# A four-layer graph network: marked adjacency plans in layer 0, bf16 counts and three-part rows in layer 1

**Trace summary.** One profiled execution on the slowest core, in us unless ns is written; L12 is line 12 of the kernel. 1 busy time (PEld: TensorE's weight loads), 2 busy tenths in 40 slices (PEclk: granted clock), 3 DMA queues, 4 the chain that ended last, 5 costly groups with the idle time before them and its releaser, 6 DMA issues. The chain is left out here.

```text
span 3551.3 us, 54356 instructions
## 1 busy us (share of the span) xinstructions
PE 2695.2 (76%) x11696; PEld 1462.8 (41%) x11697; DVE 1679.5 (47%) x4386; ACT 940.0 (26%) x1995; POOL 1222.5 (34%) x1194
## 2 busy tenths in 40 slices
PE   5999766666649999997869999989935983554440
PEld 2444211221128888886323333338833221222220
DVE  3444466666660000002138888851164766544437
ACT  1222245544421111000225555543311001111111
POOL 0000266666620000000137777730012502777760
PEclk9999866767669999999989999999977995555555
DMA  4343544444444333442368999950004643333331
GB/s 149 156 166 160 190 150 161 152 150 146 153 135 151 111 130 112 151 159 80 121 207 262 263 263 263 263 150 0 0 3 119 181 113 93 95 97 100 100 86 38
DMA packets 211694, 495.33 MB, mean 139 GB/s; under 512 B 52956, under 2 KB 92899, under 8 KB 204916
## 3 DMA queue, kind: packets, MB, share of 16 engines
q0 software_dynamic: 69056, 205.60, 19.8%
q1 hardware_dynamic: 131284, 225.38, 19.7%
q10 hardware_dynamic: 11104, 61.94, 4.3%
HBM read 373.05 MB, written 119.73 MB: 139 GB/s over the span
## 5 line engine op out<-in xcount | busy, mean ns | idle before, releaser
L1155 PE MATMUL l_summed<-acc,l_counts 128*128 128x256 f32 x2500 | 553.4, 380 | 33.1 <-DMA l_counts<-adjacency_table 33.1
L1155 PEld LDWEIGHTS l_summed<-acc,l_counts 128*128 128x128 f32 x2500 | 472.3, 190 | 96.1 <-DMA l_counts<-adjacency_table 33.5
L1396 POOL DMA_INDIRECT l2e_from_src<-message_src_table,src x392 | 376.7, 961 | 277.1 <-POOLq L1392 104.9
L773 POOL DMA_INDIRECT l_ring<-relation_table,src_type x392 | 384.7, 981 | 208.5 <-ACT l_rows L802 130.6
L1570 PE MATMUL l2e_edge_sum<-l2e_w_mix,l2e_mix 128*128 128x512 f32 x776 | 360.2, 607 | 26.5 <-DMA l2e_w_mix<-message_dst_table 26.5
L389 PE MATMUL rel_pair<-rel_weights,rel_x_t 128*128 128x512 f32 x832 | 359.8, 596 | 21.9 <-DMA rel_x_t<-in_x_t 21.9
L2255 POOL DMA_INDIRECT l3a_near_ring<-attention_table,src x196 | 211.5, 1079 | 330.7 <-PE l3a_bank L2415 179.6
L1405 ACT ACTIVATE l2e_hidden<-l2e_hidden 128x512 f32<-128x512 f32 x392 | 242.1, 630 | 250.1 <-DVE l2e_hidden L1476 248.3
L1476 DVE TENSOR_TENSOR l2e_hidden<-l2e_edge_sum,l2e_from_src 128x512 f32<-128x512 f32 x392 | 255.7, 686 | 9.5 <-PE l2e_edge_sum L1570 3.7
L389 PEld LDWEIGHTS rel_pair<-rel_weights,rel_x_t 128*128 128x128 f32 x832 | 158.9, 191 | 222.1 <-issue 222.1
L1267 POOL MEMSET acc<- 128x13312 f32 x1 | 11.2, 11192 | 684.8 <-POOLq L611 684.8
(11 more groups left out here) (373 smaller groups left out, 3617.0 us busy)
## 6 DMA issues: line engine op xcount, KB each, us to landing
l_counts<-adjacency_table SPq DMA_DIRECT2D x250, 320.0 KB, 5.1
relation_table<-acc ACTq DMA_DIRECT2D x26, 2048.0 KB, 6.4
adjacency_table<-l_counts SPq DMA_DIRECT2D x25, 1600.0 KB
l3a_row_bytes<-edge_byte_table SPq DMA_DIRECT2D x98, 192.0 KB, 3.4
l2e_dst_all<-dst_by_group_table SPq DMA_DIRECT2D x98, 128.0 KB
l2e_mix<-in_edge_attr_t SPq DMA_DIRECT2D x98, 128.0 KB
l2e_w_mix<-message_dst_table SPq DMA_DIRECT2D x98, 128.0 KB
message_src_table<-l2t_rows SPq DMA_DIRECT2D x26, 256.0 KB
```

The lines of the kernel that those rows point to most:

```text
L773: pool.indirect_dma_start(ring[:, t % RING, :], None, st.rel_rows, bass.IndirectOffsetOnAxis(ap=st.src_type[:, t:t + 1], axis=0)).then_inc ...
L1155: last = pe.matmul(bank[:, 0:D], counts[:, n % KEPT, b, :], st.acc[:, of:of + D], start=(b == 0), stop=(b == NL - 1))
L1396: pool.indirect_dma_start(from_src[:, k, :], None, st.src_rows, bass.IndirectOffsetOnAxis(ap=st.src[:, t:t + 1], axis=0)).then_inc(src_in[ ...
```

**Starting point.**

| what | value |
|---|---|
| time, median of 3 (lowest to highest) | 3564.37 us (3559.46 to 3566.12) |
| profiled execution: its own time, its span | 3552.78 us, 3551.3 us |
| granted TensorE clock, mean over the span | 0.827 of full speed |
| busy: TensorE matmul, VectorE, ScalarE, GpSimd | 76%, 47%, 26%, 34% |
| layer 0's gathers, first to last start | 414.0 to 1005.6 us |
| TensorE over 1250 to 1450 us (inside layer 1) | 198.55 of 200 us busy, clock 1.00 |
| HBM traffic | 373.05 MB read, 119.73 MB written |

**Reference program.**

```python
def L0(h, weight, norm, src, dst, rel_type):
    transformed = einsum('ni,rio->rno', h, weight)          # 16 relations
    msg = transformed[rel_type, src] * norm
    return segment_sum(msg, dst, num_segments=N)

def gcn_conv(x, row, col, w, b):                            # row, col: edges and self loops
    h = x @ w
    dinv = rsqrt(in_degree(col))
    return segment_sum(h[row] * (dinv[row] * dinv[col])[:, None], col, N) + b

def L1(x, edge_index, w1, b1, w2, b2):                      # 256 -> 300 -> 256
    return gcn_conv(relu(gcn_conv(x, row, col, w1, b1)), row, col, w2, b2)

x = layernorm(x + L0(...)); x = layernorm(x + L1(...))      # then L2 and L3
```

**Change tried.** Two things are changed. In layer 0 a bit (21, the last field that `layer0_plans` returns) in the group's plan word says whether one of its two windows has "few" visits; the window plans are read only in groups where it is set, and VectorE builds those extra one-hots one step later than before. In layer 1 the count table is bf16, and the fp32 rows are written as three bf16 addends, `high`, `mid` and `low`, multiplied as 512 columns (`high`, `mid`) and 256 columns (`low`) against the same counts. The first two convolutions run in step. If a flag says that some node may have over 128 edges (the same destination at the same place of two neighbouring tiles), the old fp32 program runs from an fp32 table. The inputs are drawn at random, and a node has 16 edges on average.

```diff
+def layer0_plans(nc, eng, st, trip):
...
+            def crowded_nodes():
+                link(dve.tensor_tensor(same[:], st.dst[:, 0:NT - 2], st.dst[:, 1:NT - 1], ALU.is_equal))
+                link(dve.tensor_reduce(crowds[:], same[:], AX.X, ALU.max))
...
+            def mark_plans():
+                few_of = plan_row[:].rearrange("a (g h) f -> a g h f", h=2)
+                link(dve.tensor_tensor(has_few[:], few_of[:, :, 0, 1], few_of[:, :, 1, 1], ALU.max))
+                link(dve.tensor_single_scalar(has_few[:], has_few[:], 1, ALU.min))
+                link(dve.tensor_single_scalar(has_few[:], has_few[:], 21, ALU.logical_shift_left))
+                link(dve.tensor_tensor(st.plans[:], st.plans[:], has_few[:], ALU.bitwise_or))
...
@@ layer 0 @@
-        counts = sb("counts", [P, 2, NL, P])
+        counts, counts_f = sb("counts", [P, 2, NL, P], BF16), sb("counts_f", [P, 2, NL, P])
...
@@ layer 0, ScalarE, evacuate, twice a group @@
+                    act.sem_inc(turn, 1)
+                    with act.If(heavy > 0):
...
+                        act.activation(counts_f[:, u // SLOT, :, place:place + FINE],
+                                       counted[h][:, 0:COUNTS].rearrange("p (b d) -> p b d", b=NL), ACT.Copy).then_inc(heavy_set, 1)
                     act.activation(counts[:, u // SLOT, :, place:place + FINE],
                                    counted[h][:, 0:COUNTS].rearrange("p (b d) -> p b d", b=NL), ACT.Copy).then_inc(evacuated, 1)
...
@@ layer 0, TensorE, count, twice a group @@
-                with pe.If(few > 0):
-                    before = few_before(nc, pe, st, q)
-                    with pe.Fori(0, few) as j:
+                with pe.If(has_few > 0):
+                    few, _ = adjacency_plan(nc, pe, st, q)
+                    with pe.If(few > 0):
+                        before = few_before(nc, pe, st, q)
+                        with pe.Fori(0, few) as j:
...
-                    windows = adjacency_plans(nc, pe, st, TURN * it + u)
...
@@ layer 0, VectorE, groups @@
-                        plans = message_plans(nc, dve, st, TURN // 2 * it + u // 2)
-                    strays(it, u, plans[u % 2])
+                        plans = layer0_plans(nc, dve, st, TURN // 2 * it + u // 2)
+                    plan = plans[u % 2]
+                    with dve.If(plan[3] > 0):
+                        build_few(it, u)
+                        dve.sem_inc(turn, 1)
+                    strays(it, u, plan)
                     build_fold(it, u)
                     if ahead or u + 1 < many:
...
-                        windows = adjacency_plans(nc, dve, st, TURN * it + u + 1)
                         fetch_keys(*following)
                         build_near(*following)
                         build_windows(*following)
-                        build_few(*following, windows)
-                    add(it, u, plans[u % 2])
+                    add(it, u, plan)
...
@@ layer 1, SyncE: two loads a convolution in place of five @@
+                    for p in range(2):
+                        low, high = HALF * p, min(HALF * (p + 1), NL)
+                        sp.dma_start(few_counts[:, n % SLOTS, low:high, :].rearrange("p b d -> p (b d)"),
+                                     st.counts[n % NL, :, P * low:P * high]).then_inc(halves_in[n % SLOTS][p], 16)
...
@@ layer 1, VectorE @@
+            def take_first_apart():
+                for i in range(NL + 2):
+                    if i < NL:
+                        dve.tensor_scalar(whole[:, i % SCRATCH, :], st.x[:, D * i:D * (i + 1)], st.dinv[:, i:i + 1], None,
+                                          ALU.mult).then_inc(whole_set, 1)
+                    if 1 <= i <= NL:
+                        b = i - 1
+                        dve.wait_ge(high_set, b + 1)
+                        dve.tensor_tensor(rest[:, b % SCRATCH, :], whole[:, b % SCRATCH, :], first_parts[:, b, 0:D],
+                                          ALU.subtract).then_inc(rest_set, 1)
+                    if i >= 2:
+                        b = i - 2
+                        dve.wait_ge(mid_set, b + 1)
+                        dve.tensor_tensor(first_parts[:, b, 2 * D:PARTS], rest[:, b % SCRATCH, :], first_parts[:, b, D:2 * D],
+                                          ALU.subtract).then_inc(parts_set, 1)
...
+            def take_second_apart(w):
+                dve.wait_ge(back_sum, w + 1)
...
+                dve.tensor_scalar(h, back[w % 2][:, 0:D], st.dinv[:, w:w + 1], None, ALU.mult).then_inc(back_read, 1)
+                dve.wait_ge(back_read, w + 1)
+                dve.tensor_copy(high, h).then_inc(cut, 1)
+                dve.wait_ge(cut, 3 * w + 1)
+                dve.tensor_tensor(r, h, high, ALU.subtract).then_inc(cut, 1)
+                dve.wait_ge(cut, 3 * w + 2)
+                dve.tensor_copy(mid, r).then_inc(cut, 1)
+                dve.wait_ge(cut, 3 * w + 3)
+                dve.tensor_tensor(low, r, mid, ALU.subtract).then_inc(back_set, 1)
...
@@ layer 1, TensorE @@
+            def bf16_block(n, b):
...
+                edges = few_counts[:, n % SLOTS, b, :]
+                if b < NL - 1:
+                    pe.matmul(bank[:, 0:2 * D], edges, parts[:, 0:2 * D], start=(b == 0), stop=False)
+                    pe.matmul(bank[:, 0:D], edges, parts[:, 2 * D:PARTS], start=False, stop=False)
...
+            def bf16_program():
+                third = NL // 3
+                for b in range(NL):
+                    bf16_block(0, b)
+                    bf16_block(1, b)
+                for n in range(2, NL):
+                    bf16_conv(n, 0, third)
+                    turn(n - 2)
+                    bf16_conv(n, third, 2 * third)
+                    hide(n - 2)
+                    bf16_conv(n, 2 * third, NL)
+                    bring_back(n - 2, back_read)
...
+            heavy = heavy_flag(nc, pe, st)
+            with pe.If(heavy < 1):
+                bf16_program()
+            with pe.If(heavy > 0):
+                fp32_program()
```

**Forecast.** The prediction took TensorE's matmuls to bound layer 1's convolutions, where the change acts most. Its sum was 3564 - 141 (bf16 blocks) + 14 (layer 1's start) - 12 (layer 0) = 3425 us, range 3385 to 3475 us.

**Effect.** The edit saved 3.8% of the run time.

The changed kernel takes 3425.71 us, median of four runs (3422.98 to 3433.12), against 3561.91 us before (3557.25 to 3566.12, four runs on the same chip). The ratio is 0.9624, 95% interval 0.9605 to 0.9643, so it is faster by 3.8%. The profiled execution took 3427.82 us, with a span of 3426.3 us and a mean granted clock of 0.816.

A forecast was written before the change was run, and what follows sets the result against it.

The forecast's parts named there:

- TensorE sets the pace of layer 1, and bf16 columns cost 0.4 ns each: Layer 1's convolutions: TensorE-bound, a bf16 block costs about 0.31 us, taken as 0.325 us with some overhead; 406 us in all.
- What the fp32 block costs: Layer 1's convolutions: 0.438 us per block of 128 source nodes, 547 us over 1250 blocks; bf16 saves 141 us.
- The start of layer 1 gives back 14 us: Layer 1's start: plus 10 us for taking first rows apart, plus 4 us for skipped code, flag and second eviction.
- Layer 0: minus 12 us: Layer 0's 98 groups: VectorE's 0.51 us before the key copy goes, gathers limit; minus 12 us, from minus 40 to plus 15.
- The other side, a clock of 1.2 GHz through layer 1: Layer 1: TensorE's clock falls while waiting, a block costs 0.65 us, kernel near 3830 us; slower by over 0.2%: 0.04.

**Why the prediction was right in its total, and wrong in two of its terms.**

The main cause: in layer 1 a block of counts costs TensorE 0.325 us as two bf16 products (512 and 256 columns) where it cost 0.432 us as one fp32 product. Over 50 convolutions of 25 blocks that is 133 us, and layer 1 became 119.5 us shorter (617.7 to 498.2 us) of the 125.0 us between the two spans. With the 256-column product of the third addend left out, a block costs 0.216 us and layer 1 loses another 130.3 us. With the counts loaded twice, so that as many bytes move as before the change, layer 1 takes 498.3 us, no change. So the columns are the cause and the halved loads are not.

That the total came out within 1 us of the forecast 3425 us is luck. The forecast change was minus 139 us; the spans moved by 125.0 us, as the blocks of layer 1 gave 8 us less than the sum had and layer 0 gave 4 us less. The medians moved by 136.2 us all the same, because the profiled execution of the kernel before lay 9 us under its median.

- **TensorE sets the pace of layer 1, and bf16 columns cost 0.4 ns each.** Right. The price came from layer 0's bf16 matmuls, 0.34 us for one and 0.50 us for two; it gave 0.31 us a block. The 0.325 us that the sum used came from adding "some overhead" with no row behind it, and it happens to be what the trace after has. The Trainium skill, "TensorE: Matmul & The Clock Gate", section "Back-to-back issue gap", gives the isolated gap at full clock as columns / 2.4 + 2.5 ns; for 512 and 256 columns that makes an estimate of 325 ns, and the trace agrees. The same section calls that formula an over-count for a stream of weight loads and matmuls and gives 131 ns for 512 columns there. This case has such a stream and does not agree: with the 256-column product left out, a block, one weight load and one 512-column matmul, took 216 ns, and the measurement decides.
- **What the fp32 block costs.** Mis-sized. The prediction took 0.438 us from a row of 51 records in 11.17 us and so 141 us of gain; the evictions of the kernel before, 259.0 us for 24 convolutions, give 0.432 us and 133 us. No record is missing (2500 stand for 1250 blocks, two a block). The records overlap: each starts 0.216 us after the one before and lasts 0.379 us, so 51 of them span 50 x 0.216 + 0.379 = 11.18 us, and dividing that by 51 counts the tail of the last one as pace.
- **The start of layer 1 gives back 14 us.** Right in size: 133.3 us less in the blocks and 119.5 us less in all leave 13.8 us. The forecast reason, that the first rows are taken apart more slowly than TensorE uses them, holds for a part: the pieces come every 0.94 us, where two blocks want 0.65 us. The two convolutions that run in step took 22.6 us (1048.3 to 1070.9 us) where their 50 blocks want 16.3 us; 3.0 us of the difference is a wait for the counts of the second convolution. The largest single part was not foreseen: 6.9 us in which TensorE waits for the second half of an eviction, while VectorE is in a 7.08 us addition of the bias to all of `x`. With that addition put behind the first two evictions the wait was 1.2 us and layer 1 took 489.8 us.
- **Layer 0: minus 12 us, because the 0.51 us ahead of the key copy go and the gathers set the floor.** The number was near (minus 8.1 us) and the reasoning failed. The idle time ahead of the key copy did go, but the gathers set no floor: four of them 1.25 us apart are 5 us a group, 490 us for 98 groups, and from first to last they took 591.6 us before and 583.9 us after. Two effects of over 25 us each, neither in the prediction, nearly cancel, so the near number is luck. The first is the bf16 count table. With the plans read as before the change, layer 0 took 603.9 us instead of 637.9; with every count store issued twice on top, 640.6 us. So the traffic of the stores cost some 35 us, and it shows as idle time of TensorE and VectorE after a store: VectorE's idle time ahead of the fold one-hot is 119.7 us before, 94.0 us with single bf16 stores, 122.3 us with doubled ones. The prediction had no term for the stores. The second is the order of VectorE's work. Going from the old plans to the marks made layer 0 25.9 us longer: the extra one-hots of a marked group are built in that group and no longer one ahead, and in 15 windows TensorE waits for them, 47.4 us in all. With the marks kept and the one-hots one group ahead again layer 0 took 574.8 us, 29.1 less than with the old plans and 55.0 less than in the changed kernel, and the whole kernel 3374.35 us.
- **The other side, a clock of 1.2 GHz through layer 1.** It didn't come. The granted clock is 0.50 in the first 2.7 us and 0.83 in the next 30.6 us, where TensorE had been idle or waited, and 1.00 from there to the end of the layer.

Why the engines stand still after a store is shown in part. VectorE's long stalls, 11 in each trace, stand where its loop of eight groups starts over. With the fp32 table, with the bf16 table and with the bf16 table stored twice, each of them has two 8 KB transfers of the instruction queue inside it, and the first of these starts only when the store is through: 6.3, 4.2 and 6.4 us after the store's issue, where the store's last packet ends after 6.0, 3.7 and 6.0 us. The stall lasts 7.3, 5.7 and 7.6 us. So by the records VectorE stands there for instructions whose transfer begins behind the store's traffic, and with the bf16 table these stalls are 18.4 us shorter in all than with the fp32 one (62.3 against 80.7 us). TensorE's stalls come once in four groups, half of them in the middle of the loop, and only 4 of 23 in the kernel before have such a transfer inside; their cause stays open. The Trainium skill, "Runtime: NRT & Kernel Launch", section "Instruction fetch mechanics", says that each sequencer fetches its instructions through a DMA queue of its own and that a taken branch outside its window stalls until the target has come. VectorE's stalls at the start of the loop agree with it; for TensorE's no run here separates a fetch from another reason.

**What to carry to other kernels.**

Where TensorE is busy without gaps, count the columns: three bf16 addends are 768 columns at 0.42 ns each and took 0.325 us where fp32 took 0.432 us, a quarter less, for the price of splitting the rows once; the start of the layer gave back about 14 us here. Leaving out a read that an engine makes in every step is worth little if the rare work behind it then starts when its consumer already stands there; keep the rare work as far ahead as it was, and the same marks bring 29 us where they had cost 26. And look for what a smaller table does where it is written, not only where it is read.

**What had not been expected of the hardware.**

Stores of 1.6 MB every 25 us or so, for which no wait of an engine stands in the trace, made a loop with branches slower: with them layer 0 took 637.9 us, with 0.8 MB each 603.9 us, and with two of 0.8 MB 640.6 us. Inside the loop the time shows as "issue" idle on TensorE (up to 4.3 us) and VectorE (up to 8.2 us) and not as a wait for a DMA; what VectorE was without can be read from the DMA records alone, where its two 8 KB instruction transfers start after the last packet of the store. Loads that doubled from 91 to 185 GB/s in layer 1, a straight program, cost nothing.
